# Reordering the stretch between two attentions: the third layer's products by halves, its end sums and the gate sums moved

### What is the reference?

```python
def _L0_gnn_ref(x, adj, weight, bias):
    y = jnp.einsum('nm,bmf->bnf', adj, x)
    y = y + x
    y = jnp.einsum('bnf,fo->bno', y, weight) + bias
    norm = jnp.sqrt(jnp.sum(y * y, axis=2, keepdims=True))
    y = y / jnp.maximum(norm, EPS)
    return y
...
def _L1_gnn_ref(x, A_shape, q, k, v):
    Q = x @ q
    K = x @ k
    A = jnp.einsum('bnd,bmd->bnm', Q, K)
    A = A / jnp.sqrt(jnp.float32(input_dimension))
    A = jnp.tanh(A / 8.0) * 8.0
    A = jnp.exp(A) * A_shape
    A = A / jnp.sum(A, axis=-1, keepdims=True)
    out = A @ x @ v
    return out
...
def _L2_gnn_ref(inputs, relation, g_w, g_b, weight, bias):
    sj = inputs @ w_j
    si = inputs @ w_i
    res = si[:, :, None] + sj[:, None, :] + relation[None] * w_r + g_b
    agg = jnp.einsum('bij,bjd->bid', res, inputs)
    return agg @ weight + bias
...
def _L3_gnn_ref(x, adj, weight, bias):
    # _cheb_basis: eye, L = eye - D^-1/2 adj D^-1/2, 2 L L - eye
    mul_L = _cheb_basis(adj)
    h = jnp.einsum('knm,bmc->kbnc', mul_L, x)
    h = jnp.einsum('kbnc,kcd->kbnd', h, weight[:, 0])
    out = jnp.sum(h, axis=0) + bias
    return jax.nn.relu(out)
x = _layernorm(x + _L0_gnn_ref(x, adj, L0_gnn_weight, L0_gnn_bias), axis=-1)
x = _layernorm(x + _L1_gnn_ref(x, adj, L1_gnn_q, L1_gnn_k, L1_gnn_v), axis=-1)
x = _layernorm(x + _L2_gnn_ref(x, adj, L2_gnn_g_w, L2_gnn_g_b, L2_gnn_weight, L2_gnn_bias), axis=-1)
x = _layernorm(x + _L3_gnn_ref(x, adj, L3_gnn_weight, L3_gnn_bias), axis=-1)
```

### What was edited?

The edit reorders the lists of four engines in `back`, and moves `end_sum` from the beginning of `front` into `back`.

- TensorE: a new helper, `laplacian_part`, applies the adjacency to one half (one PSUM bank) of the output for a range of the source chunks. The transposes of x3 stand ahead of the last three `adj_x0` steps, the first layer's second half behind the p product. The second application of the adjacency (from `xq`) is cut in four: two parts ahead of the transposes of x1, one behind them, and one behind the g and v products.
- VectorE: the norm of x3 comes ahead of most of the attention's residual; the statistics of the second norm come earlier; the steps of the gate sums (`sj_step`) and the two `end_sum` stand between other operations.
- ScalarE: `norm(3, ...)` is cut in two; the copies follow the new order; `copy_x2` comes earlier.
- GpSimd: the root of the attention's norm comes ahead of the first layer's two roots.

```diff
@@ -258,9 +258,9 @@
                 norm_root(2, i - 1)
                 if i >= 2:
                     norm_root(3, i - 2)
+                norm_root(1, i)
                 row_root(i + 1)
                 norm_root(0, i + 1)
-                norm_root(1, i)
             norm_root(1, B - 1)
             norm_root(2, B - 2)
             norm_root(3, B - 3)
@@ -309,13 +309,14 @@
                     l_ = copy(b3_rows[:, c], b3_bc[:], root_deg[:, c:c + 1])
                 l_.then_inc(S["b3_ok"], 1)
 
-            def norm(k_, b, t, first):
+            def norm(k_, b, t, first, end=C):
 
                 act.wait_ge(S[f"ln{k_}"], LN_LINKS[k_] * (b + 1))
-                for j in range(first, C):
+                for j in range(first, end):
                     l_ = nc.scalar.activation(t[:, j], t[:, j], ACT.Identity, scale=small[:, k_, ROOT, j:j + 1],
                                               bias=small[:, k_, SHIFT, j:j + 1])
-                l_.then_inc(S[f"ln{k_}_a"], 1)
+                if end == C:
+                    l_.then_inc(S[f"ln{k_}_a"], 1)
 
             def copy_x2(b):
                 act.wait_ge(S["ln1_v"], b + 1)
@@ -456,29 +457,30 @@
                 act.wait_ge(S["p2_mm"], i)
                 y0_hi(i + 1, 0, r1[:, half(0)])
                 norm(2, i - 1, x3, V_CHUNKS)
-                y0_hi(i + 1, 1, r1[:, half(1)])
-                row_squares(i + 1, 0)
                 if last:
+                    norm(3, i - 2, outb, 0, C // 2)
                     act.wait_ge(S["o_mm"], 2 * (i - 1))
                 for h in range(2):
                     x3t_hi(z_all, i - 1, h)
-                for h in range(2):
-                    r_hi(z_all, i - 1, h)
-                row_squares(i + 1, 1)
+                y0_hi(i + 1, 1, r1[:, half(1)])
+                r_hi(z_all, i - 1, 0)
                 if last:
                     act.wait_ge(S["q_lo"], 2 * (i - 1))
                 p_copy(z_all, i - 1)
+                r_hi(z_all, i - 1, 1)
+                for h in range(2):
+                    row_squares(i + 1, h)
+                norm(1, i, xas[i % 2], V_CHUNKS)
+                q_hi(z_all, i - 1, 0)
                 if last:
-                    norm(3, i - 2, outb, 0)
-                q_hi(z_all, i - 1, 0)
+                    norm(3, i - 2, outb, C // 2)
+                copy_x2(i)
+                q_hi(z_all, i - 1, 1)
                 norm(0, i + 1, xas[(i + 1) % 2], V_CHUNKS)
                 x1t_hi(i + 1, r1)
-                q_hi(z_all, i - 1, 1)
-                norm(1, i, xas[i % 2], V_CHUNKS)
                 g_hi(i + 1, r2)
                 v_hi(i + 1, r1)
                 v_scaled(i + 1)
-                copy_x2(i)
 
             start()
             back(1)
@@ -1007,8 +1009,6 @@
             def front(i):
                 nxt = i < B - 1
                 l2_ch = Count(dve, S["l2_c"], i - 1, L2_LINKS)
-                for h in range(2):
-                    end_sum(i - 2, h)
                 if nxt:
                     x0_max(i + 1)
                 sums_read(i - 1, m7)
@@ -1048,44 +1048,49 @@
                 if last:
                     ln_arg(3, i - 2)
                 row_sums(i)
+                for j in range(2):
+                    attention_residual(i, j)
+                ln_shift(2, i - 1)
+                ln_norm(2, i - 1, x3)
                 y0_lo(i + 1, 0, r1[:, half(0)])
-                for j in range(C):
-                    l_ = attention_residual(i, j)
-                    if j == C // 2:
-                        ln_shift(2, i - 1)
-                l_.then_inc(S["e1a"], 1)
-                ln_norm(2, i - 1, x3)
                 if last:
                     ln_shift(3, i - 2)
+                for j in range(2, C):
+                    l_ = attention_residual(i, j)
+                l_.then_inc(S["e1a"], 1)
                 rows = Rows(i + 1)
                 rows.begin()
                 rows.y_half(0, r1[:])
-                y0_lo(i + 1, 1, r1[:, half(1)])
                 for h in range(2):
                     x3t_lo(z_all, i - 1, h)
-                rows.y_half(1, r1[:])
-                for h in range(2):
-                    r_lo(z_all, i - 1, h)
-                rows.arg()
                 dve.wait_ge(S["e1a"], i + 1)
                 ln_stats(1, i, xa)
+                y0_lo(i + 1, 1, r1[:, half(1)])
+                r_lo(z_all, i - 1, 0)
+                rows.y_half(1, r1[:])
+                ln_arg(1, i)
+                r_lo(z_all, i - 1, 1)
+                u_part(z_all, i - 1)
+                rows.arg()
+                ln_shift(1, i)
+                ln_norm(1, i, xa)
+                q_part(z_all, i - 1, 0)
                 rows.residual()
+                q_lo(z_all, i - 1, 0)
                 ln_begin(0, i + 1, xn)
-                u_part(z_all, i - 1)
-                q_part(z_all, i - 1, 0)
+                q_part(z_all, i - 1, 1)
                 ln_shift(0, i + 1)
                 ln_norm(0, i + 1, xn)
-                ln_arg(1, i)
-                q_lo(z_all, i - 1, 0)
+                q_lo(z_all, i - 1, 1)
+                for k_ in range(2):
+                    sj_step(sj_ch, i, k_)
                 x1t_lo(i + 1, r1)
-                q_part(z_all, i - 1, 1)
-                ln_shift(1, i)
-                q_lo(z_all, i - 1, 1)
-                ln_norm(1, i, xa)
+                sj_step(sj_ch, i, 2)
+                end_sum(i - 1, 0)
                 g_lo(i + 1, r2)
                 v_lo(i + 1, r1)
-                for k_ in range(4):
-                    sj_step(sj_ch, i, k_)
+                end_sum(i - 1, 1)
+                sj_step(sj_ch, i, 3)
                 x2_lo(i)
 
             back(1, start())
@@ -1228,6 +1233,14 @@
                     for m in range(C):
                         l_ = split_product(dst[:, chunk(j)], a_hi[:, m, chunk(j)], a_lo[:, m, chunk(j)],
                                            src[:, 0, chunk(m)], src[:, 1, chunk(m)], m == 0, m == C - 1)
+                return l_
+
+            def laplacian_part(dst, src, h, first, end):
+
+                for j in range(h * C // 2, (h + 1) * C // 2):
+                    for m in range(first, end):
+                        l_ = split_product(dst[:, chunk(j)], a_hi[:, m, chunk(j)], a_lo[:, m, chunk(j)],
+                                           src[:, 0, chunk(m)], src[:, 1, chunk(m)], m == 0 and j == h * C // 2, m == C - 1)
                 return l_
 
             def adj_x0(h, first=0, last_=C, dst=r1, at=None):
@@ -1471,33 +1484,38 @@
                 adj_x0(0)
                 adj_x0(1, 0, C - 3)
                 layer0_half(i + 1, 0, r1)
-                adj_x0(1, C - 3)
                 pe.wait_ge(S["ln2_v"], i)
                 transpose_half(r0, x3, 0).then_inc(S["x3t_mm"], 1)
                 pe.wait_ge(S["ln2_a"], i)
                 transpose_half(r0, x3, 1).then_inc(S["x3t_mm"], 1)
-                layer0_half(i + 1, 1, r1)
+                adj_x0(1, C - 3)
                 pe.wait_ge(S["e1a"], i + 1)
                 for h in range(2):
                     pe.wait_ge(S["x3t_lo"], 2 * (i - 1) + h + 1)
                     project_half(r2, xq, w3s[:, 0, 0], w3s[:, 0, 1], h).then_inc(S["r_mm"], 1)
                 project(r0, xq, w3s[:, 1, 0], w3s[:, 1, 1]).then_inc(S["p_mm"], 1)
+                layer0_half(i + 1, 1, r1)
+
                 pe.wait_ge(S["r_lo"], 2 * i - 1)
                 project_half(r2, xq, w3s[:, 2, 0], w3s[:, 2, 1], 0)
+                pe.wait_ge(S["p_cp"], i)
+                laplacian_part(r0, rs, 0, 0, C // 2)
                 pe.wait_ge(S["r_lo"], 2 * i)
                 project_half(r2, xq, w3s[:, 2, 0], w3s[:, 2, 1], 1).then_inc(S["u_mm"], 1)
-
-                pe.wait_ge(S["p_cp"], i)
-                apply_laplacian(r0, rs, 0, C // 2).then_inc(S["t_mm"], 1)
-                apply_laplacian(r0, rs, C // 2, C - 1)
+                laplacian_part(r0, rs, 0, C // 2, C).then_inc(S["t_mm"], 1)
+                apply_laplacian(r0, rs, C // 2, C).then_inc(S["t_mm"], 1)
+
+                pe.wait_ge(S["q_lo"], 2 * i - 1)
+                laplacian_part(r0, xq, 0, 0, C // 2)
+                pe.wait_ge(S["q_ok"], 2 * i)
+                laplacian_part(r0, xq, 1, 0, C // 2)
                 x1_t(i + 1, r1)
-                apply_laplacian(r0, rs, C - 1, C).then_inc(S["t_mm"], 1)
+                pe.wait_ge(S["q_lo"], 2 * i)
+                laplacian_part(r0, xq, 0, C // 2, C).then_inc(S["o_mm"], 1)
                 pe.wait_ge(S["u_ok"], i)
                 g_product(i + 1, r2)
                 v_product(i + 1, r1)
-                pe.wait_ge(S["q_lo"], 2 * i)
-                for h in range(2):
-                    apply_laplacian(r0, xq, h * C // 2, (h + 1) * C // 2).then_inc(S["o_mm"], 1)
+                laplacian_part(r0, xq, 1, C // 2, C).then_inc(S["o_mm"], 1)
 
             def x3_t(z, b):
                 pe.wait_ge(S["ln2_v"], b + 1)
```

### What did one profiled run look like?

One profiled execution on the slowest core, in us unless ns is written; L12 is line 12 of the kernel. 1 busy time (PEld: TensorE's weight loads), 2 busy tenths in 40 slices (PEclk: granted clock), 3 DMA queues, 4 the chain that ended last, 5 costly groups with the idle time before them and its releaser, 6 DMA issues. The chain is left out here.

```text
span 721.6 us, 17445 instructions
## 1 busy us (share of the span) xinstructions
PE 641.3 (89%) x7398; PEld 475.4 (66%) x7398; DVE 588.1 (81%) x1521; ACT 407.5 (56%) x711; POOL 74.0 (10%) x49
## 2 busy tenths in 40 slices
PE   5597577899999899999999899999999899869894
PEld 2354444558866796658866796658866796538794
DVE  5859988678998898978998898978998897879535
ACT  6369569324592657736592658636592558523512
POOL 0111110002001110012001110012001110021002
PEclk9899888999999999999999999999999999989998
DMA  9510000001000110002000100001000100000102
GB/s 338 196 68 0 1 1 1 1 1 31 2 2 1 28 35 1 2 1 60 2 2 2 34 29 1 1 2 59 2 2 2 31 2 1 2 0 3 31 3 59
DMA packets 12446, 18.75 MB, mean 26 GB/s; under 512 B 592, under 2 KB 9040, under 8 KB 12368
## 3 DMA queue, kind: packets, MB, share of 16 engines
q1 hardware_dynamic: 12368, 17.63, 7.3%
HBM read 13.44 MB, written 4.19 MB: 24 GB/s over the span
## 5 line engine op out<-in xcount | busy, mean ns | idle before, releaser
L238 POOL TENSOR_TENSOR small<-small,minus_half 128x8 f32<-128x8 f32 x39 | 69.6, 1788 | 625.8 <-DVE small L562 322.2
L382 ACT ACTIVATE att<-r,coef 128x1024 f32<-128x1024 f32 x64 | 70.2, 1098 | 51.3 <-PE r L1208 51.3
L834 DVE TENSOR_TENSOR att<-att,adjT 128x1024 f32<-128x1024 f32 x64 | 78.1, 1220 | 16.2 <-ACT att L384 16.1
L1206 PE MATMUL r<-xq,a_hi 128*128 128x128 f16 x448 | 75.5, 219 | 3.8 <-DVE xq L785 3.8
L839 DVE SCALAR_TENSOR_TENSOR p_lo<-p_hi,att 128x1024 f16<-128x1024 f16 x64 | 77.9, 1219 | 0.0
L1206 PE MATMUL r<-rs,a_hi 128*128 128x128 f16 x448 | 75.8, 219 | 0.4
L1208 PE MATMUL r<-rs,a_lo 128*128 128x128 f16 x448 | 75.8, 219 | 0.0
L1207 PE MATMUL r<-rs,a_hi 128*128 128x128 f16 x448 | 75.8, 219 | 0.0
L1208 PE MATMUL r<-xq,a_lo 128*128 128x128 f16 x448 | 75.4, 219 | 0.0
L1207 PE MATMUL r<-xq,a_hi 128*128 128x128 f16 x448 | 75.4, 219 | 0.0
L384 ACT ACTIVATE att<-att,coef 128x1024 f32<-128x1024 f32 x64 | 73.5, 1149 | 2.1
(11 more groups left out here) (380 smaller groups left out, 2085.7 us busy)
## 6 DMA issues: line engine op xcount, KB each, us to landing
adjT<-in_adj_t SPq DMA_DIRECT2D x8, 512.0 KB, 8.1
x<-in_x SPq DMA_DIRECT2D x7, 512.0 KB, 4.8
out<-outb SPq DMA_DIRECT2D x7, 512.0 KB, 3.5
pq<-in_adj SPq DMA_DIRECT2D x2, 512.0 KB, 8.3
u<-in_adj SPq DMA_DIRECT2D x2, 512.0 KB, 9.0
tmp<-in_adj SPq DMA_DIRECT2D x2, 512.0 KB, 9.7
x2s<-in_adj SPq DMA_DIRECT2D x2, 512.0 KB, 10.3
outb<-in_x SPq DMA_DIRECT2D x1, 512.0 KB, 11.3
```

Source lines behind the costliest of these rows:

```text
L238: return nc.gpsimd.tensor_tensor(dst, src, minus_half[:], ALU.pow)
L382: nc.scalar.activation(att[:, s], dst[:], ACT.Tanh, scale=c_tanh).then_inc(S["th"], 1)
L834: tt(att[:, s], att[:, s], adjT[:, t, :], ALU.mult).then_inc(S["pm"], 1)
L1206: mm(dst, s_hi, m_hi, start=start, stop=False, skip_group_check=True)
```

### How fast was the old version?

| | before |
|---|---|
| time, median of three runs | 725.24 us |
| profiled execution, its own time | 723.83 us |
| its span in the trace | 721.6 us |
| TensorE busy | 641.3 us, 89% |
| VectorE busy | 588.1 us, 81% |
| ScalarE busy | 407.5 us, 56% |
| GpSimd busy | 74.0 us, 10% |
| mean granted TensorE clock | 0.975 |
| from one sample's end sum and residual (L1005) to the next | (610.7 - 206.3) / 5 = 80.9 us |

### What was predicted before the run?

TensorE was taken to bound the kernel between two attentions; some 2.2 us gained a stretch, less about 0.5 us, net about 1.7 us x 6 = 10 us on 725.24 us: 715 us, 8 times in 10 between 709 and 722 us.

### Faster or slower?

The kernel now needs 1.5% less time.

The changed kernel took 713.37 us (four runs, 712.91 to 714.22) where the kernel before took 724.79 us in the same comparison: a ratio of 0.9845, 95% interval 0.982 to 0.9871, so 1.55% faster. Its profiled span is 711.4 us, 10.2 us shorter than before.

What follows compares the result with a forecast made beforehand.

Steps and rivals of the forecast that it cites:

- The cause it named: Between two attentions: TensorE bounds the kernel and idles 2.7 us a stretch, six times, waiting for VectorE's low halves.
- Its two sizes: Per stretch between attentions: some 2.2 us gained of 2.7 us idle, about 0.5 us lost at the sums on x2.
- three waits for low halves: TensorE's waits for the third layer's input, its rs operand and its last operand: 5.3, 4.0 and 3.8 us over the run.
- the g and v copies: Between the value product and the next scores: these copies should just fit behind 48 products, 2.7 us.
- the shorter cover: Between the value product and next scores: only 48 products, 2.7 us, instead of the whole last product, 192 products, 10.7 us.
- the gain of a stretch: Between two attentions: most of TensorE's 2.7 us idle closes, some 2.2 us a stretch; at most about 16 us over six.
- the cost: Behind the stretch: last gate sum and x2's low half about 0.5 us late, where VectorE had 1.23 us to spare.

### Why was the prediction nearly right, and which of its steps were not?

The prediction was 715 us (709 to 722), faster with a chance of 0.87; the kernel took 713.4 us. The cause it named is the measured one. Its two sizes were both too small and it left out the clock; these errors cancelled, so that the time came within 2 us of the prediction is in part luck.

**The main cause.** TensorE bounds the kernel, and between two attentions it waited six times, mostly for the low half of an operand. The change puts other products into each of these waits. In the traces the stretch went from 47.60 to 43.80 us of TensorE's time with the same products, and TensorE is busy for all of it. One part undone at a time shows it. With x3's transposes alone put back behind the products that had covered their copies, the stretch took 45.4 us and the kernel 730.6 us; with the adjacency product again waiting for both halves of rs, the stretch took 46.0 us (47.6 where the clock fell) and the kernel 729.4 us. Both are slower even than the kernel before (725.1 us beside them), as a new wait for the maximum of x0 (xmax, below) stays in them and the clock falls more often. That wait was 2.1 us in both, as in the changed kernel, so VectorE's list took up nothing of the new loss.

**Right: what is removed, and what stays.** The prediction said that three waits for low halves, 13.1 us over the run, are closed by the early norm, by earlier transposes and by reading rs and xq by halves. 0.6 us of them is left. They do not make up all of the idle time, though: 6 x 2.7 is 16 us, and the other 3.3 us were a fourth wait, for the low half of the first layer's yT, which the move of that layer's second half behind the p product closed. In the kernel before and in the changed one:

```profile
PE r L1206 <- DVE yT L718: 10.9, 9, 5.5
```

```profile
PE r L1211 <- DVE yT L720: 7.6, 3, 5.5
```

The prediction also said that the g and v copies would still fit behind the shorter cover; no wait for them appeared.

**Too small: the gain of a stretch.** The prediction took 2.7 us of idle time as all that there was to be had, and 2.2 us as the likely gain. Measured are 3.8 us. The step that failed is taking the sum of the idle times for the time lost. The profile counts idle time from the end of the matmul before, which it puts 0.22 us behind that matmul's start, while in a stream the next one starts 0.056 us behind that start. In the kernel before:

```profile
321.36 0.22 PE L1208 MATMUL r<-w0s,yT 128*128 128x128 f16 x1
322.46 0.22 PE L1206 MATMUL av<-w3s,xq 128*128 128x128 f16 x1 [0.89 <-DVE xq L718]
```

The row says 0.89 us, but 1.10 - 0.06 = 1.04 us are lost. Six waits hide 0.16 us each, 1 us a stretch. The Trainium skill (TensorE: Matmul & The Clock Gate, Single matmul latency and Back-to-back issue gap) has this difference: (398 + N) / 2.4 ns for a single one, and N / 2.4 + 2.5 ns from one to the next in isolation, by estimate 219 and 56 ns at N = 128. The trace agrees, with 0.22 and 0.056 us. For a stream in which each matmul has its own weight load, as here, the Trainium skill (the same page, Back-to-back issue gap) puts about 81 ns at N = 128. The 192 products of the last application in the kernel before follow each other by 56 ns, and the measurement decides.

**Too small, and in another place: the cost.** The prediction put 0.5 us a stretch on the sums for x2, because VectorE idled 1.23 us there. The front, from the next scores to the next projection, became 1.8 us longer. The step that failed is reading that idle time as slack: VectorE was waiting for TensorE there, and ahead of it the maximum of x0 ended at 354.36 + 1.21 = 355.57 us, only 0.5 us before TensorE used it (356.08). In the kernel before:

```profile
354.36 1.21 DVE L598 TENSOR_REDUCE xmax<-x 128x1 f32<-128x1024 f32 x1
```

```profile
356.08 0.28 PE L1299 MATMUL m<-xmax,ones 128*128 128x1 f32 x2
```

With the second end sum now bound to TensorE's last product, 0.75 us of that sum and 3.9 us of VectorE's work behind it stand between the product and the maximum's end, and TensorE has 2.6 us of scores to cover them. It waited 2.1 us. With VectorE's work there cut by two reductions that read only a part of their input, the wait was 0.3 us, the front was as short as before, 33.3 us, and the kernel took 702.4 us, 11.0 us less than the changed kernel. With the end sums alone moved back behind x2's low half, the kernel took 707.7 us and was faster by 4 to 6 us than the changed one: the place right behind the banks that they read cost that much rather than bringing any. The gate sums' new place is the opposite case: with them put back behind the g and v halves, the stretch stayed at 43.8 us, but the wait for the maximum grew to 6.1 us and the kernel took 748.0 us.

**Left out: the clock.** No price was put on waits beyond their length. After the new wait for the maximum TensorE's granted clock fell to half (1.2 GHz) in two of five fronts, at 1.5 us each, 3.0 us together. In the kernel before, with several waits of under 1 us in place of one of 2.1 us, it stayed at 1.00 through that part of the run.

**The sum.** Predicted were (2.2 - 0.5) x 6 = 10 us. Measured by the traces: 3.8 us in each of six stretches, less 0.3 us by which the first began later, 22.5 us, less 1.8 x 5 = 9.0 us lost in the fronts and 3.0 us by the clock, leaving 10.5 us, where the spans differ by 10.2 us. The last front, which has no maximum of x0, waited 0.9 us for x2's low half and took 0.6 us longer (41.8 against 41.2 us), which more than accounts for the rest.

**What a split of the change could not show.** With the new head of the stretch alone on the old tail the kernel took 735.6 us, slower than before (723.2 us beside it): TensorE waited 2.96 us for x1's norm. The two parts undone singly cost 1.6 us (x3's transposes) and 2.2 us (rs by halves) a stretch, but that their sum is the whole 3.8 us is no division of it, as the other parts stayed in place. How the 3.8 us divide among the parts is therefore open; they hold each other up. Whether the early norm of x3 alone would be worth something was not tried.

### What carries over to other kernels?

Where one engine's list is the bound, walk along it and count from start to start, not by idle times; then ask for each operand which other product could stand in its wait. When an operation is moved to just behind the product that it reads, look at everything that stands behind it in its engine's list and what the bound engine needs from that: it now all starts with that product. One wait can cost more than several short ones of about the same sum, by the clock.

### What did the runs show of the hardware that was not expected?

On a TensorE that was otherwise busy without a gap, a wait of 2.1 us and the 16 matmuls of two or three columns behind it were followed by half the clock. The timeline of the changed kernel shows the fall:

```profile
194.13 0.38 PE L1213 MATMUL r<-g,x1T 128*128 128x512 f16 x1
194.35 0.41 PE L1211 MATMUL r<-g,x1T 128*128 128x512 f16 x1
194.56 0.62 PE L1212 MATMUL r<-g,x1T 128*128 128x512 f16 x1
194.98 0.63 PE L1213 MATMUL r<-g,x1T 128*128 128x512 f16 x1
```

From one start to the next it is 0.21 us and then 0.42 us. The Trainium skill (TensorE: Matmul & The Clock Gate, Part 1: The HAM clock gate) says that a clock gate passes half or all of the pulses by how busy the engine has been of late; the two levels and the fall behind a wait agree. The same wait of 2.1 us was followed by a fall in two of five fronts in the changed kernel, in five of five with x3's transposes put back, which added a wait of 1.1 us in each stretch, and in none of five with a wait of 2.0 us for both halves of rs in each stretch; there the clock fell behind that wait instead, in three of six. With the end sums put back, a wait of 1.4 us in each front was followed by no fall. So the length of a wait alone did not decide it, and what did is open. With those transposes back TensorE lost 1.6 us more in a stretch, from start to start (1.29 us at the transposes, 0.34 us at the first layer's second half), 10 us in all, and the kernel took 17.2 us more; 3.7 us of the rest lie in the fronts, where three more falls came, and 2.3 us ahead of the first stretch.
